# Eight half blocks more of the shared experts ahead of the routed ones, worked between the last rounds of the cross attention

**Trace summary.** The page is one execution under the profiler, slowest core; times in us unless marked ns, Lnnn a source line. Parts: engine busy times, 40 slices in busy tenths (PEclk is TensorE's granted clock), DMA queues, the critical chain, the costliest instruction groups (busy, mean ns, idle before and its releaser), DMA issues.

```text
span 4171.1 us, 75277 instructions
## 1 busy us (share of the span) xinstructions
PE 3953.7 (95%) x25210; PEld 3138.4 (75%) x25210; DVE 2894.1 (69%) x6051; ACT 2350.4 (56%) x5458; POOL 1768.5 (42%) x2191
## 2 busy tenths in 40 slices
PE   6999999979999999999589999999999999999999
PEld 6888888854444444444279999999999999999998
DVE  4666666657888888888457777777777777775333
ACT  4666666647777777777335555555555555553111
POOL 1222222233555555554315555555555555553110
PEclk9999999979999999999789999999999999999999
DMA  5000000023333333333238888888888888886221
GB/s 184 17 22 23 24 22 22 22 74 105 112 113 114 114 113 113 113 114 109 82 119 251 250 253 250 256 253 250 251 249 250 261 256 250 250 248 179 91 81 61
DMA packets 289230, 617.55 MB, mean 148 GB/s; under 512 B 71585, under 2 KB 80161, under 8 KB 288849
## 3 DMA queue, kind: packets, MB, share of 16 engines
q1 hardware_dynamic: 221136, 453.83, 33.3%
q0 software_dynamic: 67136, 157.86, 15.6%
q10 hardware_dynamic: 576, 1.05, 0.1%
HBM read 461.81 MB, written 150.21 MB: 147 GB/s over the span
## 4 chain that ended last, share of the span: by engine, by line
PE 81%; DVE 7%; DMA 5%; ACT 3%; issue 2%; SPq 1%; POOL 1%; ACTq 0%; POOLq 0%; DVEq 0%
PE ps L501 16%; PE ps L503 15%; PE ps L502 15%; PE ps L536 6%; PE ps L653 5%; PE ps L488 4%; PE ps L523 3%; PE ps L616 3%; DMA XI<-x_normed,TI 3%; PE ps L636 3%; PE ps L754 3%; PE ps L579 2%; PE ps L780 2%; DVE NM L1172 2%; ACT PX L906 2%
## 5 line engine op out<-in xcount | busy, mean ns | idle before, releaser
L501 PE MATMUL ps<-WG,XT 128*128 128x352 f32 x2416 | 807.1, 334 | 20.9 <-DVE XT L1366 18.4
L503 PE MATMUL ps<-WG,XT 128*128 128x352 f32 x2416 | 780.6, 323 | 0.0
L502 PE MATMUL ps<-WG,XT 128*128 128x352 f32 x2416 | 777.5, 322 | 0.0
L906 ACT ACTIVATE PX<-ps 128x1024 f32<-128x1024 f32 x512 | 523.2, 1022 | 275.5 <-PE ps L636 267.8
L1172 DVE TENSOR_REDUCE NM<-ps 128x2 f32<-128x1024 f32 x512 | 622.5, 1218 | 70.5 <-PE ps L616 67.7
L1649 POOL DMA_INDIRECT sum<-YO,TI x238 | 397.8, 1671 | 643.9 <-issue 530.1
L1372 DVE TENSOR_TENSOR HS<-ps,HS 128x352 f32<-128x352 f32 x302 | 158.4, 524 | 556.3 <-ACT HS L1033 554.9
L1033 ACT ACTIVATE HS<-ps 128x352 f32<-128x352 f32 x302 | 140.3, 464 | 598.3 <-PE ps L503 598.3
L501 PEld LDWEIGHTS ps<-WG,XT 128*128 128x128 f32 x2416 | 456.3, 189 | 21.6 <-DVE XT L1366 18.8
L1330 DVE TENSOR_TENSOR WG<-WL,WG 128x704 fp32r<-128x704 f32 x524 | 447.9, 881 | 27.6 <-ACT WG L1007 27.6
L502 PEld LDWEIGHTS ps<-WG,XT 128*128 128x128 f32 x2416 | 458.5, 190 | 0.0
(11 more groups left out here) (259 smaller groups left out, 8574.9 us busy)
## 6 DMA issues: line engine op xcount, KB each, us to landing
WL<-in_w_gate SPq DMA_DIRECT2D x127, 704.0 KB
WL<-in_w_up SPq DMA_DIRECT2D x127, 704.0 KB
DL<-in_w_down SPq DMA_DIRECT2D x127, 512.0 KB
kq_parts<-HL SPq DMA_DIRECT2D x64, 512.0 KB, 3.0
KS<-kq_parts SPq DMA_DIRECT2D x384, 64.0 KB
QS<-kq_parts SPq DMA_DIRECT2D x384, 64.0 KB
DL<-in_w_down SPq DMA_DIRECT2D x127, 192.0 KB
CB<-sum POOLq DMA_DIRECT2D x64, 256.0 KB, 3.0
```

Source lines behind the costliest of these rows:

```text
L501: pe.matmul(out_, lh(0), rh(0), start=first, stop=False)
L502: pe.matmul(out_, lh(0), rh(1), start=False, stop=False)
L503: return pe.matmul(out_, lh(1), rh(0), start=False, stop=last)
L906: act.activation(PX[:, n % 4, :, :], ps[:, 5 * 512:7 * 512], ACT.Exp, scale=0.25).then_inc(S["a_px"], 1)
```

**Timings so far.**

| what | value |
|---|---|
| time, median of 3 runs (lowest to highest) | 4170.01 us (4169.51 to 4177.16) |
| profiled execution, own time | 4172.9 us |
| profiled execution, span from first to last instruction | 4171.1 us |
| PE busy over the span | 3953.7 us (95%) |
| DVE, ACT, POOL busy | 2894.1, 2350.4, 1768.5 us |
| granted TensorE clock, mean over the span | 0.981 |

**Reference program.**

```python
x = x + differential_attention(layernorm(x))       # 16 heads, 32 score rows per block
x = x + cross_attention(layernorm(x), context)     # 8 heads of 16 channels, rotary
x = x + ffn(layernorm(x))
# ffn: 32 experts, top 6 of each token, out of the 2 best of 4 groups
scores = sigmoid(x @ gate_w); ...; weights = weights / sum(weights)
g = ragged_dot(xs, w_gate, group_sizes)
u = ragged_dot(xs, w_up, group_sizes)
d = ragged_dot(silu(g) * u, w_down, group_sizes)   # H 512, M 352
shared = silu(x @ sw_gate) * (x @ sw_up) @ sw_down # inner width 2 * 352, every token
out = sum(d * weights) + shared
```

**Patch.** PRE goes from 4 to 8: sixteen half blocks stand ahead of the routed pieces instead of eight, and eight fewer stand behind them. `cross_part` now ends after round 525; the last 50 rounds are issued four at a time by `ending`, whenever `second_part` (now a generator) yields, which it does twice per piece. The two shared sets are loaded by SP in eight steps in rounds 432 to 488 and split on ACT and DVE in rounds 512 to 525 (the first set one instruction every second round, the second set as a whole in rounds 524 and 525). The calculation of the table starts with piece 7 and is cut into seven parts, one per yield. `high(b + 1, 0)` moves from round 5 to 6 of a block and `away(b + 1, 0)` from 7 to 8. The on-chip tiles of the stages are laid out anew, so that the expert tiles used early lie over tiles that are free by then; the waits for the marker become single waits for what each step needs. Turned rows of the sixteen half blocks all go through PSUM bank 1 (`turn_bank`), since bank 0 is still the cross attention's.

```diff
-PRE = 4
+
+PRE, TAB = 8, 7
...
-    for n in range(16 * (NB + 4)):
+    for n in range(16 * NB + 14):
         cross_round(do, n)
+
+
+def ending(do, part):
+
+    rounds = iter(range(16 * NB + 14, 16 * (NB + 4)))
+    for _ in part:
+        for n in itertools.islice(rounds, 4):
+            cross_round(do, n)
...
         do("last", b - 1, 0)
-        do("high", b + 1, 0)
     if r == 6:
         do("copy_v", b - 1, 0)
+        do("high", b + 1, 0)
         do("low", b + 1, 0)
     if r == 7:
         do("weights", b - 4)
         do("total", b + 1, 1)
+    if r == 8:
         do("away", b + 1, 0)
-    if r == 8:
...
+    piece, at = divmod(n - (16 * NB - 80), 8)
+    if at == 0 and 0 <= piece < 8:
+        do("land", piece // 4, piece % 4)
+    if n == 16 * NB - 8:
+        do("rows", 0)
+    if 16 * NB <= n < 16 * NB + 12:
+        do("split", 0, 1)
+    if 16 * NB + 12 <= n < 16 * NB + 14:
+        do("split", 1, 6)
...
+def turn_bank(t):
+
+    return 1 if t < PRE else t % 2
...
     s1(0)
-    spl, pace = none(), (3, 3)
+    spl, pace, tab = none(), (3, 3), none()
     mid = 2 * PRE
     for n in range(N + 1):
-        if n == 1:
-            table()
+        if n == TAB:
+            tab = table()
+        if n == TAB + 3:
             go_land(2)
             go_land(3)
-        if n == 3:
-            places()
-        ahead(n + 8)
+        if n > TAB + 3:
+            ahead(n + 8)
...
         for _ in range(pace[1]):
             next(spl, None)
+        next(tab, None)
+        yield
         if n >= 1:
             s4(n - 1)
+        next(tab, None)
         if n == mid - 1:
             drain(go_split(2))
+        yield
...
             def table():
-                pe.wait_ge(S["v_xt"], 1)
+                yield
+                pe.wait_ge(S["v_end"], 1)
                 pe.matmul(bank(0, 0, 32), CST[:, C_ONE:C_ONE + 128], RM[:, NB % 2, :],
                           start=True, stop=True).then_inc(S["p_cnt"], 1)
+                yield
+                yield
+                yield
                 pe.wait_ge(S["v_tab"], 45)
...
+            def begin(k, steps):
+
+                step = early.setdefault(k, split(k))
+                for _ in range(steps):
+                    next(step, None)
```

More of the change, by code:

```diff
@@ L229, in stored, with second_part @@
         if o < PRE:
[L230 to L236, removed]
+            return "d_e%d" % (o % 2), 16 * (o // 2 + 1)
+        return "d_o%d" % (o % NO), 16 * (len(range(o % NO, o + 1, NO)) - len(range(o % NO, PRE, NO)))
+def second_part(land, split, fetch, rows, s1, s2, s3, s4, table):
+    landed, ready = {0, 1}, {0, 1}
     state = {"f": 0}
@@ L354, in build, with place @@
         RM = sb(top, "RM", [128, 2, 32])
+        def place(**later):
+            with ExitStack() as own:
+                return [sb(own, name, *shape) for name, shape in later.items()]
         ax = ExitStack()
[L358 to L373, removed]
+        [CB] = place(CB=([128, NC, 2, 512],))
         XB = sb(ax, "XB", [128, NXB, 512])
@@ L1278, in places_of, with begin @@
                 dve.tensor_scalar(SI[:, b, :], S8[:, :], -1.0, None, ALU.add).then_inc(S["v_si"], 1)
+            early = {}
+            def begin(k, steps):
+                step = early.setdefault(k, split(k))
+                for _ in range(steps):
+                    next(step, None)
             def cross_step(name, b, *at):
                 steps = {"top": top, "stats_m": stats_m, "stats_g": stats_g, "rotate": rotate, "sums": sums, "shares": shares,
-                         "join": join, "gate": gate, "narrow": narrow, "choose": choose, "weights": weights, "rank": rank, "places": places_of}
+                         "join": join, "gate": gate, "narrow": narrow, "choose": choose, "weights": weights, "rank": rank,
+                         "places": places_of, "split": begin}
                 if name in steps and 0 <= b < (16 * NB if name in ("score", "top") else NB):
@@ L1501, in places @@
                                              op0=ALU.add, op1=ALU.mult).then_inc(S["v_pl"], 1)
-            second_part(none, split, none, rows, s1, s2, s3, s4, table, places)
+            cross_part(cross_step)
+            ending(cross_step, second_part(none, split, none, rows, s1, s2, s3, s4, table))
         @block.gpsimd
@@ L1622, in rows @@
                 pool.wait_ge(S["v_wr"], r + 1)
+                if r == 0:
+                    for q in range(2):
+                        pool.wait_ge(S["d_xn%d" % q], 16 * NB // 2)
                 if r:
@@ L1676, in s4 @@
                         load_sum(C.sum[a] + NC)
-            second_part(none, lambda k: rest(12), none, rows, none, none, none, s4, none, none)
+            cross_part(cross_step)
+            ending(cross_step, second_part(none, lambda k: rest(12), none, rows, none, none, none, s4, none))
         @block.sync
@@ L1818, in fetch @@
                     sp.wait_ge(S["v_tab"], 47)
+                    for q in range(2):
+                        sp.wait_ge(S["d_sc%d" % q], 96 * NB // 2)
                 w = BLK if a < NPAIR else BLK // 2
```

229 lines of the change are left out of this document (122 added, 107 removed).

**After the run.** New time over old: 0.9838, so faster.

| | median, us (lowest to highest) | runs |
|---|---|---|
| before | 4171.15 (4169.51 to 4177.16) | 5 |
| changed | 4102.64 (4101.02 to 4108.76) | 5 |

The ratio is 0.9838, with a 95% interval of 0.9825 to 0.9852: 1.6% faster. The direction was right and the size was not. The profiled execution of the changed kernel took 4102.64 us (span 4100.8), 70.3 us of span less than the one before, where 50.6 were forecast.

What follows compares the result with a forecast made beforehand. PE bounds the last stage but idles 63.2 of 154.9 us in the passage. Last stage -52.0 and passage +1.4 (-0.9 + 2.0 + 0.3) give -50.6: 4172.9 to 4122.3, less 2.9 to the runs' median, 4119 us; range 4111 to 4129.

Steps and rivals of the forecast that it cites:

- Point 8: Cross attention: the keys' split one round later is covered by ACT's wait for PE; +0.3 us (0 to 0.6).
- The certain term, -52.0 us: Last stage: four blocks leave, each costing its full 12.99 us on PE; -52.0 us.
- Points 1 to 6, the passage: Cross attention to experts: start, half blocks, rounds' PE work, waits and clock put the mark at 2157.8 us, -0.9 us.
- points 1 and 2: Rounds 512 to 525 cost 2.0 us (0 to 4.3) on ACT; with set s1 next, first half block's matmul at 2037.2 us.
- point 5: Passage, PE's waits: 4.4 us for the table, two gates of 0.78, about 1.2 behind the first half block; sum 7.2.
- point 6: Passage: two clock ramps, at the first half block and behind the table; 4.0 us (0 to 8).
- Point 7: Rounds 432 to 488: four of eight weight loads delay a row of maxima, at most 3.4 us; taken as +2.0 us.
- Point 9: Routed rows: first table entry 1.5 us late, covered by gate and up matmuls; 0 taken, up to 3 us without cover.
- The loads on the path: Rival: six table loads each hold back a step PE waits for, 7.7 us, 4127 us; chance 0.05.
- the drain in series: Rival: rounds keep their 36.4 us beside the sixteen half blocks, 24 us more, 4143 us; chance 0.09.
- the half clock: Rival: PE never gets full clock while items and rounds alternate, up to 109 us more, 4228 us; chance 0.05.
- All hidden: Rival: small row not held up, table wait 2.5 us, clock stays up; 9 to 11 us less, 4108 us; chance 0.13.

**Why the prediction was wrong, point by point.**

**Point 8 is the step that failed**: "covered by ACT's wait for PE ... +0.3 (0 to 0.6)" for the split of the keys a round later. It looked at ACT's queue, and at POOL only in the first block. The step that POOL does on the heels of the split had a neighbour on DVE that I did not look for, and in this case the neighbour gained: 16.9 us in the 27 blocks in which M had been held, of the -18.8 us that the cross attention measured over all. The experiments with the move alone (-18.3 us of cross attention, 18.0 of it in these blocks) and without it (+20.2 us of cross attention) put the number on this one step. The row that would have told it stood in the trace of before: an instruction whose median is five times its lowest duration, on the chain that ended last in block after block, with an end that fell on the end of a POOL instruction. The Trainium skill ("SBUF — State Buffer", section Who interferes with whom) has the rule: DVE and POOL share a pair of ports to the on-chip memory (SBUF), which one instruction holds to its end while the other is blocked; on DVE's side it can concern the plain form of an operation with a constant (not the one that also writes its accumulator), and it concerns instructions with two inputs from that memory beside a POOL instruction that reads it. The runs agree with each part: 0.95 us for the plain form, 0.19 with the accumulator, 0.74 and 0.97 for two inputs. They show who is held and how long; the ports are the Trainium skill's reason for it. The chain that ended last in the kernel before, three blocks running:

```profile
1319.58 0.97 DVE M L1244
...
1354.52 0.96 DVE M L1244
...
1389.43 0.96 DVE M L1244
```

**The certain term, -52.0 us.** The last stage is 49.6 us shorter between the two profiled executions. Its length scatters by one to three microseconds (366.3 to 367.6 in the kernels with four blocks in front, 314.0 to 316.8 in those with eight), and the middles of these ranges differ by 51.6. Right.

**Points 1 to 6, the passage.** The sum was right to 0.6 us (-0.3 measured, -0.9 forecast), which is closer than this stretch repeats: a second execution of the changed kernel had 153.0 us in place of 154.9, and the kernels with four blocks in front lie between 152.5 and 156.0. Its parts were close:

- The first half block (points 1 and 2) was put at 33.7 us behind the last NM (2037.2 - 2003.55); it came after 32.7.
- PE's waits (point 5): 4.4 us for er, measured 3.85; two gates of 0.78, as measured (the third in the list lies ahead of the first half block); and "about 1.2 us more" behind the first half block, where XB and rc cost 0.94 and 1.01 and, behind the second, SV 0.64, together 2.6. The sum is 8.0 where 7.2 were forecast. The reason given for the 1.2 us, a table load in ACT's row, is not borne out: the kernel before has the same two waits in its drain, where no load stands (rows below).
- The sign "nowhere else in the passage more than 1.5 us" failed: PE waited 4.75 us for XT ahead of the first half block. Point 2 had that time in its start of the first half block, though not as a wait.
- Clock (point 6): the granted clock was 0.86 over the 22.3 us from the first half block and 0.89 over the 15 us around the table, which is at most 3.1 and 1.7 us, 4.8 where 4.0 were forecast.
- Together -1.0 + 0.8 + 0.8 = +0.6, the difference of the sums.

PE's timeline in the drain of the kernel before, for the waits of point 5:

```profile
2032.62 0.63 PE L488 MATMUL ps<-CST,ox 128*128 128x128 f32 x4 [0.94 <-DVE XB L1211]
...
2034.26 1.02 PE L488 MATMUL ps<-CST,rc 128*128 128x128 f32 x4 [1.01 <-ACT rc L970]
```

**Point 7, the weights' loads**, was mis-sized: +2.0 us forecast. Among PE's waits in the last rounds of the cross attention a row of maxima stands once, 0.61 us:

```profile
1889.93 0.49 PE L647 MATMUL ps<-QS,KS 49*128 49x512 f32 x2 [0.61 <-DMA QS<-NT]
```

In the other six executions of kernels with these loads it stands there once too, with 0.3 to 0.8 us. In three of the four places no wait shows, so the lower end was the better choice.

**Point 9** took 0 and left up to 3 us: PE waits once, 0.7 us, for the first routed rows, which the entries lead to, 17 us behind the mark. The kernel before waited 0.8 us there, so this cost nothing.

**The rivals.** The loads on the path, the drain in series, no gain and the half clock did not happen. The changed kernel has its eight table loads, 1.28 us each, but PE's waits for XB, rc and SV behind them are within 0.1 us of those in the drain before, where no load stands. All hidden gave 4108 us, nearer to the time than the forecast, but for another reason: the waits and the clock that it would have saved were there, and 20 us came from a place that no case named. Its sum does not come out either: 1.9 us of wait, 4.0 of clock and 2.0 of loads make 7.9 us, not 9 to 11, and so 4111 us. The bounds of points 1, 5, 6 and 7, added up, give 4109 to 4131 rather than 4111 to 4129. The time lies below all of them.

**What to carry to other kernels.**

Before a step is moved, list what every engine that it touches runs beside it, at the old place and at the new one, and compare the median of each small instruction with its lowest duration: a wait inside an instruction counts as busy time, has no releaser, and is found in no list of waits (the chain that ended last does show it, as M with 0.96 us). Work that is moved from a stage where an engine is full to one where it idles gains the idle time that it fills, and no more; count the idle time that is left, not the pieces. And when a wait is taken away, look at the next instruction of the same queue before the theory is given up: the wait may have moved there.

**What the hardware showed that was not expected.**

An instruction of 0.18 us on 128x32 elements took 0.77 us more beside an instruction of another engine with which it shares no data. POOL's instruction took 1.26 to 1.29 us in either case, so the one that came second paid all of it; POOL was always the first here, and no run shows the other order. And not every DVE instruction at that place was held: MATCH_REPLACE8 started while POOL was at work (1389.22 behind 1389.07) and took its usual 0.18 us. In the five kernels that leave the split in its old place it ran so 134 times, and never took longer. T, which reads a PSUM bank and only one wide tile of the other on-chip memory, ran beside POOL's instruction 34 times at its usual 0.75 us.
